# Last quantised feed-forward: fewer steps in its chains, rounding shared by two engines, dummy products between; last expert tile with one expert

**Profile.** How to read it: one execution, slowest core, us unless ns; L and a number is a source line. 1 busy time by engine, 2 the same in 40 slices (tenths; PEclk the granted TensorE clock), 3 DMA queues, 4 the chain that set the end, 5 groups by cost and what they waited for, 6 DMA issues and landing times.

```text
span 646.9 us, 13518 instructions
## 1 busy us (share of the span) xinstructions
PE 568.4 (88%) x5390; PEld 360.5 (56%) x5391; DVE 329.9 (51%) x524; ACT 231.9 (36%) x367; POOL 96.4 (15%) x77
## 2 busy tenths in 40 slices
PE   9998999999999996969999999999988974689505
PEld 6765665656656563867455555555566654566201
DVE  1346543465544553363433444334325789765796
ACT  0243334334433333220433344333321362463524
POOL 0011121111211111002122122221130004603000
PEclk9999999999999998977999999999979997799658
DMA  9003224041440400023000000000026000000001
GB/s 347 30 25 149 68 121 184 8 182 33 153 149 38 186 0 16 14 62 97 19 33 24 24 32 32 32 25 24 25 70 208 0 2 2 1 2 1 0 0 62
DMA packets 11420, 40.12 MB, mean 62 GB/s; under 512 B 2042, under 2 KB 5810, under 8 KB 10114
## 3 DMA queue, kind: packets, MB, share of 16 engines
q1 hardware_dynamic: 9570, 34.76, 15.0%
q0 software_dynamic: 1824, 4.98, 2.3%
HBM read 35.28 MB, written 4.46 MB: 61 GB/s over the span
## 4 chain that ended last, share of the span: by engine, by line
PE 43%; issue 38%; DVE 10%; POOL 4%; DMA 3%; ACT 2%; POOLq 0%; SPq 0%; DVEq 0%; ACTq 0%
PE ps L605 13%; PE ps L638 8%; PE ps L274 4%; POOL arena L1500 3%; PE ps L623 2%; PE ps L708 2%; PE ps L423 2%; DVE experts L1325 2%; PE ps L258 2%; DMA arena<-ys 1%; PE ps L514 1%; PE ps L266 1%; PE ps L756 1%; PE ps L598 1%; DMA arena<-hs,row_in 1%
## 5 line engine op out<-in xcount | busy, mean ns | idle before, releaser
L605 PE MATMUL ps<-experts,arena 128*64 x304 | 97.0, 462 | 1.2 <-ACT arena L915 1.2
L608 PE MATMUL ps<-arena 128*64 128x352 f32 x304 | 97.0, 462 | 0.0
L448 PE MATMUL ps<-hn,arena 128*128 128x480 f32 x192 | 83.8, 579 | 3.6 <-ACT arena L842 1.2
L1080 DVE TENSOR_TENSOR arena<-ps,arena 128x480 f32<-128x480 f32 x32 | 19.5, 652 | 88.0 <-PE ps L462 88.0
L605 PEld LDWEIGHTS ps<-experts,arena 128*64 128x64 f32 x304 | 40.0, 137 | 42.1 <-issue 26.3
L638 PE MATMUL ps<-experts,arena 128*64 x228 | 54.6, 390 | 4.8 <-issue 2.3
L514 PE MATMUL ps<-arena 128*128 128x480 f32 x128 | 57.4, 593 | 1.4 <-ACT arena L876 1.1
L448 PEld LDWEIGHTS ps<-hn,arena 128*128 128x128 f32 x192 | 34.4, 189 | 42.5 <-issue 32.6
L1500 POOL TENSOR_TENSOR arena<-arena,stat 128x960 f32<-128x960 f32 x16 | 28.8, 1798 | 186.5 <-DVE stat L1093 186.5
L640 PE MATMUL ps<-hn,arena 128*64 128x256 f32 x228 | 54.7, 391 | 0.0
L274 PE MATMUL ps<-mean_w 128*128 128x128 f32 x318 | 49.3, 320 | 1.1 <-DVE eps L1049 1.1
(11 more groups left out here) (209 smaller groups left out, 942.7 us busy)
## 6 DMA issues: line engine op xcount, KB each, us to landing
experts<-experts_dram SPq DMA_DIRECT2D x8, 2176.0 KB, 8.7
arena<-w_qkv_dram SPq DMA_DIRECT2D x8, 512.0 KB, 3.5
arena<-w_out_dram SPq DMA_DIRECT2D x8, 256.0 KB, 2.6
arena<-ys SPq DMA_DIRECT2D x4, 480.0 KB, 6.8
experts<-w_up_dram SPq DMA_DIRECT2D x1, 1024.0 KB, 10.8
experts<-w_down_dram SPq DMA_DIRECT2D x1, 1024.0 KB, 12.7
arena<-x_patches_dram SPq DMA_DIRECT2D x2, 480.0 KB, 4.7
arena<-x_patches_dram SPq DMA_DIRECT2D x1, 960.0 KB, 7.1
```

The source lines that it names most:

```text
L448: mm = pe.matmul(bank(banks[n]), w_qkv[:, k, col:col + P], hn[:, k, c * GC:(c + 1) * GC, 0:GRP], start=(k == 0), stop=(k == DK - 1))
L605: pe.matmul(ps[0:HALF, j, 0:FH], x_T[:, b, k, 0:HALF], experts[:, e, k * 2 * F + j * FH:k * 2 * F + (j + 1) * FH], start=(k == 0), stop=(k ...
L608: mm = pe.matmul(ps[HALF:P, j, 0:FH], x_T[:, b, k, HALF:P], up_b[:, k, j * FH:(j + 1) * FH], start=(k == 0), stop=(k == DK - 1))
L1080: dve.tensor_tensor(sc[:, c, :, r, 0:GRP], bank(2 + r).rearrange("p (g k) -> p g k", g=GC), mask0[:, i, r, :].unsqueeze(1).broadcast_to([P ...
```

**Timings so far.**

| what | before |
|---|---|
| time, median of 3 runs (lowest to highest) | 647.63 us (647.28 to 648.7) |
| the profiled execution's own time, and its span | 648.74 us, 646.9 us |
| mean granted TensorE clock over the span | 0.943 |
| busy share of the span: TensorE, VectorE, ScalarE, GpSimd | 88%, 51%, 36%, 15% |
| granted clock, 590 to 600 / 600 to 610 / 610 to 620 / 620 to 630 / 630 to 640 us | 0.85 / 0.50 / 0.84 / 0.50 / 0.77 |
| TensorE busy in those stretches of 10 us | 6.81 / 3.52 / 5.15 / 0 / 7.29 us |
| VectorE: 16 range reductions of the hidden values, 128x960 each | from 609.10 to 626.15 us, one every 1.06 us |
| VectorE: rounding and clipping of the hidden values | from 628.49 to 639.13 us, 0.71 and 0.77 us of each 128x960 |

**Computes.**

```python
def _affine_quantize(x):
    amin, amax = (jnp.min(x), jnp.max(x))
    scale = jnp.maximum((amax - amin) / 255.0, 1e-08)
    zp = jnp.clip(jnp.round(-amin / scale) + QMIN, QMIN, QMAX)      # -128 .. 127
    q = jnp.clip(jnp.round(x / scale) + zp, QMIN, QMAX)
    return (q, scale, zp)
...
def _qlinear(x, W, b):
    xq, sx, zx = _affine_quantize(x)
    wq, sw = _sym_quantize(W)
    acc = jnp.einsum('bsh,oh->bso', xq - zx, wq)
    return acc * (sx * sw) + b
h = _qlinear(x, W1, b1)               # 256 -> 1024
h = jax.nn.gelu(h, approximate=False)
out = _qlinear(h, W2, b2)             # 1024 -> 256
...
h = h + _L0_ffn_ref(_layernorm(h), ...)     # 8 experts, the best 2 of each row
...
h = h + _L1_ffn_ref(_layernorm(h), ...)
```

**Patch.**

- The last expert tile works on its first half alone: no products with the second expert's weights, no wait for their copies, and no copy of its down weights.
- The layer norm's scaling and the maximum are one instruction; the minimum is taken over 480 columns at a time.
- The chain of small steps gives the inverse scale after three; ScalarE then scales and adds MAGIC, VectorE takes it away and clips to the low bound into bf16, and clips to the high bound in a second instruction.
- The up products go group by group over both halves, with one Gelu over 960 columns; ranges are reduced over 1, 2, 2, 2 and 1 groups.
- The down products go half by half. The first half's result is scaled by ScalarE and added by GpSimd, the second's by VectorE; the store is four transfers.
- TensorE issues dummy products between its waits: 14 and 22 ahead of the up products, 36, 36, 36, 8 and 28 ahead of the down products.

```diff
+LEVEL_STEPS = 8
+RANGE_ROWS = (0, 1, 3, 5, 7, 8)
...
             for c in range(NC):
-                sp.wait_ge(final, c + 1)
-                sp.dma_start(out[:, :, c * TC:(c + 1) * TC], out_sb[:, :, c * TC:(c + 1) * TC]).then_inc(out_done, 16)
-            sp.wait_ge(out_done, 32)
+                for m in range(DK):
+                    sp.wait_ge(final[c], m + 1)
+                    sp.dma_start(out[:, m, c * TC:(c + 1) * TC], out_sb[:, m, c * TC:(c + 1) * TC]).then_inc(out_done, 16)
+            sp.wait_ge(out_done, 16 * NC * DK)
...
-            def up(t, b, e, banks):
-                pe.wait_ge(up_staged, 2 * t + banks[0] // 2 + 1)
+            def up(t, b, e, banks, both=True):
+                if both:
+                    pe.wait_ge(up_staged, 2 * t + banks[0] // 2 + 1)
                 for j in banks:
                     for k in range(DK):
-                        pe.matmul(ps[0:HALF, j, 0:FH], x_T[:, b, k, 0:HALF],
-                                  experts[:, e, k * 2 * F + j * FH:k * 2 * F + (j + 1) * FH],
-                                  start=(k == 0), stop=(k == DK - 1))
-                        mm = pe.matmul(ps[HALF:P, j, 0:FH], x_T[:, b, k, HALF:P], up_b[:, k, j * FH:(j + 1) * FH],
+                        mm = pe.matmul(ps[0:HALF, j, 0:FH], x_T[:, b, k, 0:HALF],
+                                       experts[:, e, k * 2 * F + j * FH:k * 2 * F + (j + 1) * FH],
                                        start=(k == 0), stop=(k == DK - 1))
+                        if both:
+                            mm = pe.matmul(ps[HALF:P, j, 0:FH], x_T[:, b, k, HALF:P], up_b[:, k, j * FH:(j + 1) * FH],
+                                           start=(k == 0), stop=(k == DK - 1))
                     mm.then_inc(up_done, 1)
 
             def expert_at(t):
...
-                pe.wait_ge(down_staged, t + 1)
+                if both:
+                    pe.wait_ge(down_staged, t + 1)
                 for f in range(6):
-                    pe.matmul(ps[0:HALF, 6, 0:D], hid_T[:, b, f, 0:HALF],
-                              experts[:, e, W2_AT + f * D:W2_AT + (f + 1) * D], start=(f == 0), stop=(f == 5))
-                    mm = pe.matmul(ps[HALF:P, 6, 0:D], hid_T[:, b, f, HALF:P], down_b[:, f * D:(f + 1) * D],
-                                   start=(f == 0), stop=(f == 5))
+                    mm = pe.matmul(ps[0:HALF, 6, 0:D], hid_T[:, b, f, 0:HALF],
+                                   experts[:, e, W2_AT + f * D:W2_AT + (f + 1) * D], start=(f == 0), stop=(f == 5))
+                    if both:
+                        mm = pe.matmul(ps[HALF:P, 6, 0:D], hid_T[:, b, f, HALF:P], down_b[:, f * D:(f + 1) * D],
+                                       start=(f == 0), stop=(f == 5))
                 mm.then_inc(down_done, 1)
 
             def expert_tile(u, b, at=2):
...
                 if at > 0:
                     turn_hidden(t - 1, 1 - b, at == 1)
-                up(t, b, e, (2, 3))
+                up(t, b, e, (2, 3), at != 3)
                 if at != 3:
                     turn_rows(u + b, 1 - b)
                 if at > 0:
...
-            down(NSLOT - 1, 0)
+            down(NSLOT - 1, 0, both=False)
 
 
             pe.wait_ge(att1_in, 48)
...
             pe.wait_ge(w_q_set, 2)
-            for n in range(NC * HM):
-                c, m = n // HM, n % HM
-                if m == 0:
-                    pe.wait_ge(x_q_set, c + 1)
-                if n >= 8:
-                    pe.wait_ge(hid1_set, n - 7)
-                for k in range(DK):
-                    mm = pe.matmul(bank(n % 8), w_up_q[:, k, m * P:(m + 1) * P], x_q[:, k, c * TC:(c + 1) * TC],
-                                   start=(k == 0), stop=(k == DK - 1))
+            pe.wait_ge(x_range, 3)
+            keep_warm(pe, 14, 0)
+            pe.wait_ge(x_all, 1)
+            keep_warm(pe, 22, 0)
+            for m in range(HM):
+                for c in range(NC):
+                    if m == 0:
+                        pe.wait_ge(x_q_set, c + 1)
+                    if m >= 4 and c == 0:
+                        pe.wait_ge(hid1_set, m - 3)
+                    for k in range(DK):
+                        mm = pe.matmul(bank(2 * (m % 4) + c), w_up_q[:, k, m * P:(m + 1) * P],
+                                       x_q[:, k, c * TC:(c + 1) * TC], start=(k == 0), stop=(k == DK - 1))
                 mm.then_inc(up1_done, 1)
-            pe.wait_ge(hid1_set, HM * NC)
-            for k in range(HM):
-                pe.wait_ge(hid_q_set, k + 1)
-                for c in range(NC):
+            pe.wait_ge(hid1_set, HM)
+            for n in range(2, 5):
+                pe.wait_ge(hid_range, 2 * n)
+                keep_warm(pe, 36, 0)
+            pe.wait_ge(hid_range, 10)
+            keep_warm(pe, 8, 0)
+            pe.wait_ge(hid_all, 1)
+            keep_warm(pe, 28, 0)
+            for c in range(NC):
+                for k in range(0, HM, 2):
+                    pe.wait_ge(hid_q_set, c * HM // 2 + k // 2 + 1)
                     for m in range(DK):
-                        mm = pe.matmul(bank(2 * c + m), w_down_q[:, k, m * P:(m + 1) * P],
-                                       hid_q[:, k, c * TC:(c + 1) * TC], start=(k == 0), stop=(k == HM - 1))
-                        if k == HM - 1:
+                        for k2 in (k, k + 1):
+                            mm = pe.matmul(bank(2 * c + m), w_down_q[:, k2, m * P:(m + 1) * P],
+                                           hid_q[:, k2, c * TC:(c + 1) * TC], start=(k2 == 0), stop=(k2 == HM - 1))
+                        if k2 == HM - 1:
                             mm.then_inc(down1_done, 1)
 
         @block.scalar
...
-            stage_down(NSLOT - 1)
 
 
             load_table(act, ACT.Sqrt)
...
             load_table(act, ACT.Gelu)
-            for c in range(NC):
-                act.wait_ge(x_rounded, c + 1)
-                act.activation(x_q[:, :, c * TC:(c + 1) * TC], x_m[:, :, c * TC:(c + 1) * TC], ACT.Copy,
-                               bias=-MAGIC).then_inc(x_q_set, 1)
-            for n in range(NC * HM):
-                c, m = n // HM, n % HM
-                act.wait_ge(up1_done, n + 1)
-                act.activation(hid1[:, m, c * TC:(c + 1) * TC], bank(n % 8), ACT.Gelu, bias=b_up[:, m:m + 1],
+            act.wait_ge(x_inv, 1)
+            for c in range(NC):
+                act.activation(x_m[:, :, c * TC:(c + 1) * TC], hn_dense[:, :, c * TC:(c + 1) * TC], ACT.Copy,
+                               bias=MAGIC, scale=q_stat[:, 28:29]).then_inc(x_rounded, 1)
+            for m in range(HM):
+                act.wait_ge(up1_done, m + 1)
+                act.activation(hid1[:, m, :].rearrange("p (c t) -> p c t", c=NC),
+                               ps[:, 2 * (m % 4):2 * (m % 4) + 2, 0:TC], ACT.Gelu, bias=b_up[:, m:m + 1],
                                scale=q_stat[:, 20:21]).then_inc(hid1_set, 1)
-            for m in range(HM):
-                act.wait_ge(hid_rounded, m + 1)
-                act.activation(hid_q[:, m, :], hid1[:, m, :], ACT.Copy, bias=-MAGIC).then_inc(hid_q_set, 1)
+            act.wait_ge(hid_inv, 1)
+            for n in range(HM):
+                c, m = n // 4, n % 4 * 2
+                part = hid1[:, m:m + 2, c * TC:(c + 1) * TC]
+                act.activation(part, part, ACT.Copy, bias=MAGIC, scale=q_stat[:, 52:53]).then_inc(hid_rounded, 1)
+            for m in range(DK):
+                act.wait_ge(down1_done, m + 1)
+                if m == 0:
+                    act.wait_ge(hid_step, LEVEL_STEPS)
+                act.activation(out_sb[:, m, 0:TC], bank(m), ACT.Copy, scale=q_stat[:, 21:22]).then_inc(out_scaled, 1)
 
         @block.vector
         def _(dve):
...
                 ln_dve_invert(dve, 3, c)
-                ln_dve_scale(dve, 3, c)
-                dve.wait_ge(hn_set, 6 + c + 1)
-                part = hn_dense[:, :, c * TC:(c + 1) * TC]
-                dve.tensor_reduce(q_stat[:, 12 + c:13 + c], part, AX.XY, ALU.max).then_inc(x_range, 1)
-                dve.tensor_reduce(q_stat[:, 14 + c:15 + c], part, AX.XY, ALU.min, negate=True).then_inc(x_range, 1)
-
-            def levels(at, all_reduced, step_sem, n):
-
+                dve.wait_ge(ln_spread, 6 + c + 1)
+                for k in range(DK):
+                    n = 2 * c + k
+                    dve.tensor_tensor_reduce(hn_dense[:, k, c * TC:(c + 1) * TC], ln_xc[:, c, k, :], bank(6 + c),
+                                             1.0, -3e38, ALU.mult, ALU.max,
+                                             accum_out=q_stat[:, 12 + n:13 + n]).then_inc(hn_set, 1)
+                for k in range(DK):
+                    n = 2 * c + k
+                    dve.wait_ge(hn_set, 6 + n + 1)
+                    dve.tensor_reduce(q_stat[:, 16 + n:17 + n], hn_dense[:, k, c * TC:(c + 1) * TC], AX.X, ALU.min,
+                                      negate=True).then_inc(x_range, 1)
+
+            def levels(at, all_reduced, step_sem, inv_sem, factor, w):
 
```

(122 more changed lines are left out.)

**Outcome.** New time over old: 1.0169, so slower.

| what | before | after |
|---|---|---|
| time, median (lowest to highest) | 648.13 us (647.28 to 648.7) | 659.87 us (658.86 to 661.26) |
| ratio, with its 95% interval | | 1.0169 [1.0144, 1.0194] |
| span of the profiled execution | 646.9 us | 658.3 us |
| mean granted TensorE clock | 0.943 | 0.961 |
| TensorE busy (share of the span) | 568.4 us (88%) | 606.2 us (92%) |

What follows compares the result with a forecast made beforehand. VectorE and reductions across partitions set the pace, but dummies outlast TensorE's waits: until 650, down products 6.4 us to 656.3, scaling 1 us, store 3.4, 660.7, less 2.5, span 658.2. Predicted 658.5 us, range 654.5 to 661.5.

Steps and rivals of the forecast that it cites:

- The last expert tile: Last expert tile: its 2.22 us wait ends about 1.5 us earlier; with the clock dip probably gone, 2.5 us together.
- The price of a dummy: TensorE, last feed-forward: each dummy is two matmul records and takes about 0.215 us at the full clock.
- Program order: TensorE, last feed-forward: dummies run ahead of the real products and outlast the waits; up products wait until 607.5, down until 650.
- The cold starts: TensorE, dummies ahead of up and down products: slow clock at the start adds 1.7 us, then 1.5 us.
- Merged maximum: Last layer norm: the maximum merged into the scaling takes 1.1 us off each half's range, 2 us in all.
- Gelu in 8 pieces: After the up products: 8 pieces of an estimated 1.17 us, ending near 617.5, 1 us earlier than the old 618.49.
- Store: End of the kernel, after the last scaling: takes about 3.4 us as before.
- the clock dip behind the wait: Last expert tile, TensorE: the dip probably goes; counted with the shorter wait as 2.5 us together.
- The sum: Last feed-forward to the end: terms reach 660.7, less 2.5 us of the expert tile, 658.2, against a span of 646.9.
- the first group of dummies: Ahead of the up products: 14 and 22 dummies from near 598.3, 7.7 us plus 1.7 us cold start, until 607.5.
- The other side: Dummies at half price, 0.107 us, fit their waits; other gains save some 9 us: 638.5 us; chance of faster 0.05.

**Why the prediction was right.**

The main cause of the measured 11.7 us is the 180 dummy products. These are products that nobody reads, put into TensorE's waits to keep its clock up. They stand ahead of the real products in TensorE's program order, each costs 0.225 us at the full clock, and the waits they were put into are shorter. With them taken out, and nothing else, the kernel took 639.83 us in place of 659.87; added alone to the kernel before, they took it from 648.68 to 668.05 us. Their 20 us outweigh some 9 us that the shorter chain and the expert tile save.

The stage from the layer norm's last scaling to the end, read from the traces (us):

| stretch | before | after | no dummies | half of them |
|---|---|---|---|---|
| start of the layer norm's last scaling | 597.91 | 594.68 | 592.12 | 593.59 |
| from there to the first partition reduction | 3.80 | 3.25 | 3.30 | 3.52 |
| to the first up product | 4.77 | 8.44 | 3.61 | 4.15 |
| to the end of the last Gelu | 12.01 | 9.46 | 10.86 | 9.57 |
| to the first down product | 13.22 | 32.31 | 14.07 | 16.24 |
| to the end of the last scaling | 11.71 | 7.69 | 10.36 | 7.68 |
| to the end of the span | 3.48 | 2.47 | 2.38 | 2.45 |
| the stage in all | 49.0 | 63.6 | 44.6 | 43.6 |

The two rows that grew from before to after are those ahead of the up and the down products, by 3.67 and 19.09 us; every other row shrank. Two lines of the kernel before on which the first column rests:

```profile
597.91 1.22 DVE L303 TENSOR_TENSOR hn<-arena,ps 128x480 f32<-128x480 f32 x2 [1.62 <-PE ps L282]
...
631.71 4.85 PE L821 MATMUL ps<-experts 128*128 128x480 bf16 x16 [16.55 <-ACT experts L1044]
```

Point by point:

- **The price of a dummy.** The forecast took 0.215 us each from 8 dummies (16 matmul records) that took 1.96 us in the trace before, not half of that as by a count of one record for each. That reading was a little low: 1.96 us over 8 is 0.245 us, and without the overhang of the last record (0.27 us long) 15 steps are 0.225 us a dummy. After: 288 records in 32.42 us, 0.1126 us a record and 0.225 us a dummy, so the term was 1.5 us short over 144. The Trainium skill, "TensorE: Matmul & The Clock Gate", section "Wait — 56ns, not 53.3ns?", has matmuls of 128 columns 55.6 ns apart at the full clock, and "FP8 and Floating Point Precision", section "TensorE Precision Notes", has true fp32 take four passes: an estimate from the two pages is 0.222 us, and the trace with 0.225 agrees.
- **Program order.** The forecast was that the dummies, not the data, would set the start of the real products. It holds in both places: the up products start 3.8 us after their input is there (606.37 against 602.53), the down products 11.9 us after the last of theirs (648.14 against 636.22). Half of the dummies, whose later 72 end only 2.3 us after the first piece of the down products' input, cost nothing in the time: 638.75 us. So it is not the number of dummies that costs, but what stands beyond the wait. Nor do they slow the other engines: a range reduction of 128x1920 on VectorE took 2.14 us beside dummies and 2.14 to 2.15 us without.
- **The cold starts.** 1.7 us was put down for the first group and 1.5 us for the second. The first was paid: its 72 records took 9.90 us, and 8.28 in an execution in which the clock had stayed up, 1.6 us less. The second was not: after 2.87 us of idle time the clock was still 1.00, so this term of the sum was wrong. That it and the one in the price of a dummy, both 1.5 us, cancel is luck.
- **What the chain gives.** Merged maximum: the second half's scaling starts 4.78 us after the first half's scale begins to be spread over the partitions, in place of 6.25, and the partition reduction comes 3.25 us after it in place of 3.80: 2.0 us, as forecast. Some 0.4 us of it is not the chain's: with the old chain and dummies added the 6.25 were 5.88 us. Gelu in 8 pieces of 960 columns: 8.45 us for all, 1.06 each, where 1.17 was estimated; from the first up product to the last Gelu it took 9.46 us, where the forecast's sum had 10.0. Store: 2.47 us from the last scaling to the end, where 3.4 as before was taken. These two add 1.4 us to the gain. The shorter rounding (one piece of 128x960 every 1.01 us in place of 1.32) gives nothing in the changed kernel, because TensorE is behind it; without dummies it counts. No run takes the parts of the chain out one by one; by the traces the stage from the last scaling on takes 44.6 us without dummies in place of 49.0 before.
- **The last expert tile.** From the last turning of hidden values to the mixing of the second half of the rows it takes 18.48 us in place of 21.45, 3.0 us less where 2.5 was forecast: 1.5 us from the wait, and 1.5 from the products, which run at the full clock (2.73 us in place of 4.23). The other traces agree: 18.41 to 18.46 us in three more with the one-expert tile, 21.72 us in one more with the old tile. The forecast held it probable that the clock dip behind the wait would go. It left the tile's products, but in the changed kernel's trace the clock was down later, from 477 to 485 us, mostly over dummies that the kernel before has too, and no part of the 3.0 us was lost by it. At the last layer norm the changed kernel's trace is only 1.8 us earlier, but the same work reached it 4 us apart in two kernels, and over all traces the first half's scaling starts at 586.82 to 590.99 us with the new tile and at 592.75 and 593.53 with the old one. What the tile is worth to the time was not measured by itself; the traces speak for some 3 us.
- **The sum.** It gave a span of 658.2 us, and 658.3 was measured; so close a match is luck in part. Besides the two errors of 1.5 us that cancel, the store was 0.9 us shorter than taken and Gelu's stretch 0.5 us, while the layer norm came 0.7 us later than forecast and the first group of dummies with its cold start took 9.74 us in place of 9.2 (the forecast's own terms, 598.3 and 7.7 and 1.7, add up to 607.7 and not to its 607.5). The time that was predicted, 658.5 us, is that span with hardly anything added, though a time is 1.8 us above its span here (660.11 against 658.3); measured was 659.87 us.
- **The other side.** The forecast's 638.5 us, for dummies so cheap that they fit their waits, is what the kernel takes where they don't stand in the way: 639.83 us with none, 638.75 with half of them.

**What to carry to other kernels.**

Filler work on an in-order engine must end before the data that the next real instruction waits for; measure one filler in a trace at both clocks (here two records and 0.225 us each, more after idle time) and compare each group with its own wait. A wait ahead of a filler group only delays it and does not cap it. Try the change without the filler first: here that kept 9 us of gain that the filler turned into a loss of 12, and the clock that it held was worth about 1 us by two traces.

**What the runs showed of the hardware that was not expected.**

- The granted clock doesn't fall after a fixed idle time. After 1.99 us of idle it fell to 0.5 in two executions (the changed kernel, and the one with half of the dummies), and stayed at 1.0 in a third; after 2.87 us it stayed, and after 4.40 us (the kernel before with dummies) it was 1.0 when work began again and 0.5 two us later:

```profile
622.00:623.00 1.00, 0.32 (x2) 1.00 0.00 0
623.00:624.00 1.00, 1.00 (x9) 0.75 0.00 0
624.00:625.00 1.00, 1.00 (x7) 0.50 0.00 0
```

- It also fell without any idle time just ahead: in the changed kernel's trace TensorE was busy without a break from 471.99 us on, and the clock went from 1.00 to 0.50 between 477 and 479, during products whose operands have only 16 partitions (16x384 and 16x256). With no dummies in the last feed-forward, and the same work here, it stayed at 1.00.

```profile
476.00:477.00 1.00, 1.00 (x5) 1.00 0.00 0
477.00:478.00 1.00, 1.00 (x4) 0.78 0.32 131
478.00:479.00 1.00, 1.00 (x3) 0.50 0.02 1
```

- On VectorE the multiplication that also gives the maximum takes no longer than the plain one: 0.65 us for 128x480 from PSUM, and 0.08 us for reading the maximum out, against 0.65 and a reduction of 1.15 us for each 128x960 before.
- Taking away the constant that rounds, and clipping to the low bound, 128x960 from f32 into bf16, took 0.72 us, where f32 into f32 took 0.71 us for rounding and 0.77 us for clipping before; clipping to the high bound, bf16 into bf16, took 0.47 us. By the Trainium skill, "VectorE: DVE Perf Modes", section "What auto-detection actually checks", a faster mode is taken where every tensor is 16-bit besides lying in SBUF with a single source; the traces agree, though the two steps differ in their arithmetic too, which no run separates.
